# Expert blocks between the last attention tiles: 24 of them planned from the first 16 tiles, the last four tiles routed as one group

## The diff under test

NA goes from 9 to 24. The early plan is made from the first 16 tiles, in slot T - 3 and not T + 4, by VectorE alone (before, TensorE spread the entries over the partitions). The first 24 blocks use eight row buffers of their own, three of them in the tile of x's transpose; `wo` moves to the upper half of `w1_raw`. SyncE loads the first ten blocks while the last tiles run, ScalarE the others. On TensorE blocks 0 and 1 stand in and right behind slot T + 2, blocks 2 to 5 between slots T + 4 and T + 5. VectorE interleaves them with its own last slots, and the second part of the table is made in three pieces between blocks. The last four tiles are one routing group rather than three and one, and GpSimd's sends of these tiles stand one by one between its block steps. The tails of the experts are padded by ScalarE rather than SyncE. The last two tiles' head outputs are transposed into another bank (`ps_last`). The second part of the table, which is only indented and cut in three functions, is left out here.

```diff
         XR, XS, AHEAD = 11, 4, 4
-        EARLY_ROWS = [4, 5, 6, 7, 8, 10, 9, 4, 5]
-        LATE_ROWS = [0, 1, 2, 3, 6, 7, 8, 10, 9, 4, 5]
-        row_buf = EARLY_ROWS + [LATE_ROWS[k % XR] for k in range(NB - len(EARLY_ROWS))]
+        EARLY_ROWS = [11, 12, 13, 7, 4, 8, 5, 6]
+        LATE_ROWS = [0, 1, 2, 3, 9, 10] + EARLY_ROWS
+        row_buf = [EARLY_ROWS[b % 8] if b < 24 else LATE_ROWS[(b - 24) % 14] for b in range(NB)]
...
-        GROUPS = [(t, U) for t in range(0, T - U, U)] + [(T - U, GT), (T - GT, GT - 1), (T - 1, 1)]
+        GROUPS = [(t, U) for t in range(0, T - U, U)] + [(T - U, GT), (T - GT, GT)]
...
-        TAB, PLAN, NA = 20, 20, 9
+        TAB, PLAN, NA, SP_LOADS = 20, 11, 24, 10
...
-            slots(sp, slot)
-
-            sp.wait_ge(kv_ready, T)
-            sp.dma_start(wo, d["wo"]).then_inc(wo_in, 16)
-            for half in range(2):
+            def load(b):
+                row_buffer_free(sp, b)
+                src = sp.value_load(tab_row[0:1, bass.ds(b, 1)], min_val=0, max_val=ROWS - BR)
+                sp.dma_start(xrow[row_buf[b]], routed_x[bass.ds(src, BR)]).then_inc(xrow_in[row_buf[b]], 16)
+            def load_biases(half):
                 sp.wait_ge(scores_ready, T - 1 + half)
                 for e in range(half * E // 2, (half + 1) * E // 2):
                     sp.dma_start(b1[:, e], d["b1"][e]).then_inc(b1_in, 16)
+            def turn(b):
+                if b < XS:
+                    sp.wait_ge(y_ready, T - XS + b + 1)
+                sp.wait_ge(x_hi_done, b + 1)
+                sp.wait_ge(x_lo_done, b + 1)
+                if b >= XS:
+                    sp.wait_ge(hidden_ready, 2 * (b - XS + 1))
+                sp.dma_start_transpose(xts[:, b % XS], xsplit[:, b % XS]).then_inc(xts_in[b % XS], 16)
+            some_slots(slot, 0, T + 1)
+            sp.wait_ge(kv_ready, T)
             sp.wait_ge(a_step, PLAN)
             for s in range(TOPK):
                 for n in range(GT):
-                    sp.wait_ge(sent[s][n], 16 * (NG - 2))
+                    sp.wait_ge(sent[s][n], 16 * (RING // GT))
+            load(0)
+            load(1)
+            load(2)
+            sp.wait_ge(w1_lo_done, W1C * E)
+            sp.dma_start(wo, d["wo"]).then_inc(wo_in, 16)
+            load_biases(0)
+            sp.wait_ge(sprod_ready, T)
+            load(3)
+            turn(0)
+            load_biases(1)
+            turn(1)
+            sp.wait_ge(vprod_ready, T - 1)
+            load(4)
+            sp.wait_ge(exp_ready, T)
+            load(5)
+            turn(2)
             sp.wait_ge(vprod_ready, T)
-            sp.wait_ge(sprod_ready, T)
-            sp.wait_ge(exp_ready, T)
-            sp.wait_ge(ot_ready, T)
...
-            steps(block_slot, 0, LAST)
+            for b in range(6, SP_LOADS):
+                load(b)
+            for b in range(3, NB):
+                turn(b)
             for b in range(NB - 4, NB):
                 g_out_done(sp, b)
...
+                if m * U + j == T + 2:
+                    steps(block_slot, 4, 4)
...
+                    if b == 1:
+                        pe.wait_ge(diff_ready, T)
+                        pe.wait_ge(lat_copied, T)
+                        pe.wait_ge(ot_copied, T - 2)
...
-            some_slots(slot, 0, T + 4)
-            pe.wait_ge(a_step, 14)
-            pe.wait_ge(diff_ready, T)
-            for k in range(2):
-                mm = pe.matmul(ps_s[:, k * P:(k + 1) * P], ones[:], diag[:, k], start=True, stop=True)
-            mm.then_inc(a_mm, 1)
-            some_slots(slot, T + 5, T + U)
-            steps(block_slot, 0, 4)
+            some_slots(slot, 0, T + 2)
+            steps(block_slot, 5, 5)
+            some_slots(slot, T + 3, T + 4)
+            steps(block_slot, 6, 9)
+            some_slots(slot, T + 5, T + 6)
+            steps(block_slot, 10, 15)
             pe.wait_ge(table_step, TAB - 2)
             for k in range(2):
                 mm = pe.matmul(ps_r[:, k * P:(k + 1) * P], ones[:], diag[:, k], start=True, stop=True)
             mm.then_inc(tab_mm, 1)
-            steps(block_slot, 5, LAST)
+            steps(block_slot, 16, LAST)
...
+                if m * U + j == T + 4:
+                    steps(block_slot, 4, 5)
...
             def block_slot(m, j, steady):
                 i = m * 3 + j
-                if i == NA - 2:
+                if 10 <= i < 10 + E:
+                    act.wait_ge(table_step, 1)
+                    pad_tail(act, i - 10)
+                b = i + AHEAD
+                if b == NA:
                     act.wait_ge(tails_padded, 16 * (E + NB - USED))
                     for s in range(TOPK):
                         for n in range(GT):
                             act.wait_ge(sent[s][n], 16 * NG)
                     act.wait_ge(table_step, TAB)
-                for b in range(NA, NA + 3) if i == NA - 2 else [i + AHEAD]:
-                    if i >= NA - 2 and b < NB:
-                        row_buffer_free(act, b)
-                        src = act.value_load(tab_row[0:1, bass.ds(b, 1)], min_val=0, max_val=ROWS - BR)
-                        act.dma_start(xrow[row_buf[b]], routed_x[bass.ds(src, BR)]).then_inc(xrow_in[row_buf[b]], 16)
-
-                b, jb, live, past = block_of(m, j, 1, steady)
+                if SP_LOADS <= b < NB:
+                    row_buffer_free(act, b)
+                    src = act.value_load(tab_row[0:1, bass.ds(b, 1)], min_val=0, max_val=ROWS - BR)
+                    act.dma_start(xrow[row_buf[b]], routed_x[bass.ds(src, BR)]).then_inc(xrow_in[row_buf[b]], 16)
+                b, jb, live, past = block_of(m, j, 0, steady)
                 if live:
...
-            some_slots(slot, 0, T + 5)
+            some_slots(slot, 0, T + 1)
             steps(block_slot, 0, 2)
-            some_slots(slot, T + 6, T + U)
+            some_slots(slot, T + 2, T + 3)
             act.activation(warm[:], mhalf[:], ACT.Sigmoid)
-            act.wait_ge(w2_in, 16 * LATE_LOADS)
-            steps(block_slot, 3, LAST)
+            steps(block_slot, 3, 3)
+            some_slots(slot, T + 4, T + 5)
+            steps(block_slot, 6, 6)
+            some_slots(slot, T + 6, T + 6)
+            steps(block_slot, 7, LAST)
...
-                if at == T + 4:
-                    send_seconds(T - U, GT)
-                    pool.wait_ge(vprod_ready, T - 1)
-                    pool.tensor_copy(twin[:, :, D:D + 1], second[:, T - GT:T, 0:1]).then_inc(id_set, 1)
...
-                b, jb, live, past = block_of(m, j, 1, steady)
+                b, jb, live, past = block_of(m, j, 0, steady)
...
-            some_slots(slot, 0, T + 5)
+            some_slots(slot, 0, T + 1)
+            steps(block_slot, 0, 2)
+            some_slots(slot, T + 2, T + 3)
+            steps(block_slot, 3, 3)
+            some_slots(slot, T + 4, T + 4)
+            steps(block_slot, 4, 5)
+            some_slots(slot, T + 5, T + 5)
+            send_seconds(T - U, GT)
+            pool.wait_ge(vprod_ready, T - 1)
+            pool.tensor_copy(twin[:, :, D:D + 1], second[:, T - GT:T, 0:1]).then_inc(id_set, 1)
             pool.memset(mhalf3[:], -0.5).then_inc(const_set, 1)
             pool.wait_ge(const_set, 2)
-            pool.wait_ge(w2_in, 16 * LATE_LOADS)
             pool.wait_ge(id_set, copies + 1)
-            steps(block_slot, 0, 2)
-            for t in range(T - GT, T - 1):
-                send_first(t)
-            steps(block_slot, 3, 3)
-            for t in range(T - GT, T - 1):
-                send_twin(t)
-            steps(block_slot, 4, 4)
+            steps(block_slot, 6, 7)
+            send_first(T - 4)
+            steps(block_slot, 8, 8)
+            send_first(T - 3)
+            steps(block_slot, 9, 10)
+            send_first(T - 2)
+            steps(block_slot, 11, 11)
             send_first(T - 1)
+            steps(block_slot, 12, 13)
+            send_twin(T - 4)
+            steps(block_slot, 14, 14)
+            send_twin(T - 3)
+            steps(block_slot, 15, 16)
+            send_twin(T - 2)
+            steps(block_slot, 17, 17)
             send_twin(T - 1)
-            steps(block_slot, 5, LAST)
+            steps(block_slot, 18, LAST)
...
             def plan_early_blocks():
...
+                first_row = ids[:, 0:NA].rearrange("p (k o) -> p k o", o=1).broadcast_to([P, NA, E])
+                plan(dve.tensor_tensor(count_a[:], run[:], base8[:], ALU.subtract))
+                plan(dve.tensor_scalar(full_i[:], count_a[:], -BR, None, ALU.bitwise_and))
+                plan(dve.tensor_copy(full[:], full_i[:]))
+                plan(dve.tensor_tensor_scan(rows_to[:], ones[:, 0:E], full[:], 0.0, ALU.mult, ALU.add), then=False)
+                plan(dve.tensor_scalar(spare[:], full[:], -1.0, float(CAP), ALU.mult, ALU.add))
+                plan(dve.tensor_tensor(passed_a[:], first_row, rows_to[:].rearrange("p (o e) -> p o e", o=1).broadcast_to([P, NA, E]),
+                                       ALU.is_ge))
```

(107 more changed lines are left out.)

48 lines of the change are left out of this document (16 added, 32 removed).

## What the kernel has to compute

```python
q = rope(heads(x @ Wq + bq)); k, v = split(heads((x @ Wdown + bdown) @ Wup + bup)); k = rope(k)
att = softmax(einsum('bthd,btgd->bthg', q, k) / sqrt(Dh))
x = layernorm(x + einsum('bthg,btgd->bthd', att, v) @ Wout + bout)
val, idx = top_k(softmax(x @ Wg.T), 2); val = val / (val.sum(-1) + 1e-9)
comb = (one_hot(idx) * val[..., None]).sum(-2)
for e in range(8):
    a, b = split(x @ W1[e].T + b1[e])
    out = out + ((a * sigmoid(b)) @ Wo.T + bo) * comb[..., e]
return layernorm(x + out)
```

## Where the time went without the edit

| | before |
|---|---|
| median of 3 runs | 714.82 us |
| lowest, highest | 712.76, 715.57 us |
| the profiled execution: its own time | 716.41 us |
| the profiled execution: span of the trace | 714.6 us |
| busy over the span, TensorE matmul | 627.9 us (88%) |
| busy, VectorE | 607.7 us (85%) |
| busy, GpSimd | 525.1 us (73%) |
| busy, ScalarE | 268.5 us (38%) |
| mean granted TensorE clock | 0.948 |

### Profiler output for the unedited kernel

One profiled execution on the slowest core, in us unless ns is written; L12 is line 12 of the kernel. 1 busy time (PEld: TensorE's weight loads), 2 busy tenths in 40 slices (PEclk: granted clock), 3 DMA queues, 4 the chain that ended last, 5 costly groups with the idle time before them and its releaser, 6 DMA issues.

```text
span 714.6 us, 12185 instructions
## 1 busy us (share of the span) xinstructions
PE 627.9 (88%) x3209; PEld 444.9 (62%) x3209; DVE 607.7 (85%) x948; ACT 268.5 (38%) x748; POOL 525.1 (73%) x450
## 2 busy tenths in 40 slices
PE   6999999999998999988697228699999999939994
PEld 5788888878886887876585123244444444418883
DVE  2799999999998999988999955598988888837994
ACT  2224353343433342523242241344444334313554
POOL 3687968869899998989786564577776766638671
PEclk9999999999999999999999558899999999978998
DMA  6220200202112112121116346678777878559952
GB/s 213 82 73 17 89 30 15 89 23 85 63 46 104 45 45 104 46 102 32 44 53 231 121 129 171 152 195 206 195 204 200 187 196 206 165 184 389 375 201 89
DMA packets 86928, 92.86 MB, mean 130 GB/s; under 512 B 45229, under 2 KB 69549, under 8 KB 85838
## 3 DMA queue, kind: packets, MB, share of 16 engines
q1 hardware_dynamic: 64606, 52.08, 25.4%
q0 software_dynamic: 8816, 27.21, 10.7%
q10 hardware_dynamic: 13440, 12.79, 7.1%
HBM read 49.50 MB, written 33.24 MB: 116 GB/s over the span
## 4 chain that ended last, share of the span: by engine, by line
PE 31%; POOL 25%; issue 24%; DMA 8%; DVE 8%; SPq 2%; POOLq 1%; ACT 1%; ACTq 1%; DVEq 0%
PE ps_s L549 12%; POOL sprod L921 9%; POOL routed_g L974 4%; POOL w_raw L1000 4%; DMA xtok<-w_raw 3%; DVE ps_o L1215 3%; POOL routed_x L874 3%; POOL w_lo L935 3%; PE ps_kv L650 2%; PE ps_q L650 2%; DMA sprod<-routed_g 2%; PE ps_t L650 2%; PE ps_s L650 2%; PE ps_q L584 2%; PE ps_kv L596 2%
## 5 line engine op out<-in xcount | busy, mean ns | idle before, releaser
L921 POOL TENSOR_TENSOR sprod<-qt,kv 128x4096 f32<-128x4096 f32 (+1 forms) x32 | 222.3, 6947 | 37.5 <-ACT kv L764 28.0
L549 PE MATMUL ps_s<-sprod,eye 128*128 128x256 f32 x1024 | 234.3, 388 | 12.0 <-POOL sprod L921 8.4
L549 PEld LDWEIGHTS ps_s<-sprod,eye 128*128 128x128 f32 x1024 | 197.1, 195 | 46.4 <-POOL sprod L921 11.2
L1215 DVE TENSOR_REDUCE ps_o<-vprod 128x256 f32<-128x4096 f32 x32 | 141.3, 4416 | 0.0
L1158 DVE TENSOR_TENSOR vprod<-ps_p,kv 128x4096 f32<-128x4096 f32 x32 | 141.2, 4413 | 0.0
L974 POOL DMA_INDIRECT routed_g<-vprod,row_id x71 | 70.6, 994 | 23.4 <-issue 12.9
L874 POOL DMA_INDIRECT routed_x<-x,posi x60 | 60.0, 1000 | 30.0 <-POOL x L891 14.3
L736 ACT COPY ot<-ps_t 128x256 f32<-128x256 f32 x32 | 11.9, 373 | 168.2 <-PE ps_t L568 133.1
L964 POOL TENSOR_TENSOR w_raw<-kv,w_raw 128x256 bf16<-128x256 f32 x45 | 29.9, 664 | 25.6 <-ACT w_raw L812 25.3
L1000 POOL TENSOR_TENSOR w_raw<-sprod 128x512 f32<-128x512 f32 x32 | 39.9, 1267 | 7.1 <-DMA sprod<-routed_g 6.5
L608 PE MATMUL ps_y<-wout,ot 128*128 128x264 f32 x128 | 36.1, 406 | 5.4 <-issue 4.0
(11 more groups left out here) (246 smaller groups left out, 1205.5 us busy)
## 6 DMA issues: line engine op xcount, KB each, us to landing
sprod<-routed_g SPq DMA_DIRECT2D x32, 512.0 KB, 7.9
w_raw<-in_w_dram SPq DMA_DIRECT2D x8, 1024.0 KB, 5.2
kv<-routed_x ACTq DMA_DIRECT2D x40, 129.0 KB, 2.5
xtok<-in_x_dram SPq DMA_DIRECT2D x32, 128.0 KB, 2.1
sprod<-in_b_dram SPq DMA_DIRECT2D x8, 512.0 KB, 6.1
out_dram<-vprod ACTq DMA_DIRECT2D x8, 512.0 KB, 3.6
xt<-in_xT_dram SPq DMA_DIRECT2D x31, 128.0 KB, 2.2
routed_x<-pad SPq DMA_DIRECT2D x15, 129.0 KB, 3.0
```

The lines of the kernel that those rows point to most:

```text
L549: mm = pe.matmul(ps_s[:, 0:HG], eye[:], sprod[:, b, k], start=(k == 0), stop=(k == DH - 1))
L921: pool.tensor_tensor(sprod[:, b, d0:DH].rearrange("p d (h g) -> p d h g", h=H), qr, kr, ALU.mult).then_inc(sprod_ready, 1)
L1215: dve.tensor_reduce(osum, vprod[:], AX.X, ALU.add).then_inc(norm_step, 1)
```

## Timing with the edit

The edit saved 3.1% of the run time.

The changed kernel takes 692.45 us (median; 689.05 to 693.49) where the kernel before, timed beside it, takes 713.79 us: ratio 0.9693, 95% interval 0.9648 to 0.9737. It is faster by 3.1%, some 21 us. The profiled execution has a span of 691.7 us.

A forecast was written before the change was run, and what follows sets the result against it. At the seam a serial chain through VectorE, the last routing and the table bounds the kernel, with no computing engine full. Seven blocks at 2.6 us give 18 us, less 2 for waits: 699 us, range 688 to 711.

The forecast's parts named there:

- the seam: Between attention tiles and expert blocks: a serial chain through VectorE, the last tiles' routing and the table bounds the kernel.
- the two holes on TensorE: TensorE stands from 386.1 to its first block at 428.12 and again before 454.97; the change removes both.
- The second hole: TensorE's wait before the start at 454.97, which the forecast called block 8; the table then need be ready by block 24.
- The plan of 24 blocks: Inside the attention tiles: wider VectorE operations cost 3 us, so VectorE is through with the last heads at 414.
- seven blocks ahead: On VectorE: block 15 done near 462, where block 8 starts before; seven blocks at 2.6 us are 18 us.
- Sixteen blocks and the rest of routing and table: VectorE's work after the last heads: sixteen blocks 37.6 us, last routing, rest of plan and table about 10.
- 2 us more for waits in the new order: At the seam: 2 us taken back from the 18 us gain for waits in the new order.
- GpSimd keeps pace: GpSimd reaches block 15 in about VectorE's time: eight late sends at 1.27 us each, beside 1.9 us a block.
- The last stage is untouched: Behind the blocks, which run at TensorE's pace, the last stage does not change.
- The way to the other side: Block work between the last tiles delays GpSimd's sends and last routing by 20 us: time 720 us; slower had 0.08.

## Looking back

### Why the prediction was right, and where its terms were off

**The main cause.** The change is faster by 20 to 21 us for two reasons. The larger is that blocks run while the last tiles are still routed and the table is still made. With the last routing and the table put in front of all blocks, and the rest of the change kept, the kernel took 703.75 us where the changed one took 692.29 beside it: 11.5 us, of which 8.3 lie in the engines' order behind the last tile (VectorE, TensorE and ScalarE) and the last 3.1, not well separated, in the two blocks between the tiles. This is probably more than the old order costs: that kernel also has TensorE's block 0 behind the table's matmuls, the kernel before ahead of them, and block 0 started 4.0 us later than in the kernel before with 24 early blocks and the `count_a` edit below (425.18 against 421.16). The 24 early blocks are what allows the new order, since the table need not be there before block 24. Put alone into the kernel before, in the change's queues (the pads of the tails moved from SyncE to ScalarE), they gave 5.9 us, through the wait that they remove before block 6.

The smaller reason is the attention tail. The plan's subtraction `count_a` stood for 6.42 us behind GpSimd's operations in slot T - 1; in its new place it stands for 2.29. With nothing changed but one of its operands, taken from PSUM, the kernel before became 6.1 us faster.

The sum can be made from either end, and the ends don't quite meet. From the changed kernel, 11.5 (order) and 6.1 (`count_a`) make 17.6 of the 20.0 us by which it beat the one before on that chip. From the kernel before, `count_a` and the 24 early blocks together gave 12.3 us in another timing, and 7.7 to 9 us are left for the early plan and loads and the order. So the order is worth 8 to 11 us, and some 3 us are not assigned to one part. That the order alone would do, without the early plan and the early loads, is not shown: no run tried it.

Point by point:

- *TensorE is idle at the seam and the seam is a serial chain through VectorE, the routing and the table.* Right in outline: with the table first TensorE waited 12.73 us for VectorE's routing and 4.42 us for its plan before the first block. But the two holes on TensorE that the forecast names were ended by something else in the kernel before. Into the first block the chain runs over the early plan (on VectorE at 415.27), seven loads that SyncE issues one after another (416.79 to 424.15) and a transpose that lands at 427.97. The second hole was put down to the table and the last sends. The table was there at 433.95, but the last of the eight pads, issued by SyncE between its transposes, landed at 446.97, and ScalarE loaded the next rows only then. The change moves these pads too.

- *The plan of 24 blocks adds 3 us to the attention tiles, so VectorE is through at 414 instead of 411.* Wrong in sign. The new plan does take 4.8 us (313.63 to 318.42), but it replaces an operation that cost 6.42 us in a later slot, and the last heads were done at 402.68 instead of 408.20: 5.5 us sooner, not 3 later. (The 411 was read from a row of the gate logits behind the last heads.) The forecast read the plan by its operations and didn't look at the old plan's first one, which stood in the trace with 6.42 us for 128x8 elements.

- *VectorE starts block 8 at 457.87 before, and would be done with block 15 near 462: seven blocks ahead.* The row was block 6. Blocks take the three pairs of banks in turn, and the start at 454.97 is on the pair of blocks 0, 3 and 6; a count of starts gives 6. So the lead was sized two blocks too small, 5.2 us. Block 15 was done at 467.82, where block 6 was done at 461.88 and block 15 at 485.95 before, and block 18 starts 19.5 us sooner (469.48 against 488.99).

- *Sixteen blocks and the rest of routing and table are 47.6 us of VectorE's work, and 2 us more for waits in the new order.* The work was right, the waits far too little. From the last heads to the end of block 15 VectorE was busy for 47.1 of 65.1 us and stood for 18.0. Of these, 1.65, 1.15, 1.06, 3.75 and 2.20 us, 9.8 in all, lie ahead of block 2's second bias, since it has blocks 0 and 1 ahead of the last tile's gate logits, which block 2 waits for (6.02 us on TensorE).

- *GpSimd keeps pace.* Not quite. With sends between its block steps it was busy 24.90 of the 30 us from 440 to 470 and the blocks came at 2.96 us (block 9 at 440.76, block 24 at 485.10), not 2.6. With the 24 early blocks and the PSUM operand on the kernel before, where the sends of the last tiles lie ahead of most blocks, GpSimd was busy 19.79 of the same 30 us and block 9 to block 24 came at 2.81.

- *The last stage is untouched.* Right: 87.3 and 87.5 us from the last block's start to the end.

- *The way to the other side, sends and routing delayed by block work.* It happened in small: the last group's routing ended at 430.06 rather than 425.66. GpSimd stood 4.76 us for it before its first late send (430.91), and ScalarE computed nothing for 3.92 us around its step 10, where it waits for the table's first operation (436.04) and then issues the first pad and a load. What this cost was not measured; the loads of the blocks themselves need the table only from block 24 on.

So 699 us lay inside the range, 6.5 us above the 692.45 measured, and the nearness is partly luck, since large errors cancelled. VectorE began 11.3 us sooner than forecast (heads done at 402.68, not 414), stood 16 us longer than forecast (18.0, not 2), and so was done with block 15 at 467.82, 4 us later than forecast with its waits. Against that stand the two blocks of lead that were not counted. At the end of block 15 the changed kernel was 18.1 us ahead (467.82 against 485.95), where the forecast had 16; the rest of the gain comes behind it, where the forecast had nothing.

One part of the trace's difference stays unexplained: 3.5 us that the blocks behind block 18 gain as small holes for transposes go (138.3 to 134.8 us). In the kernel before with one routing group, the same stretch took 137.9 us, with the PSUM operand alone 136.1, with the 24 early blocks in the change's queues 135.7, and with both of these 134.9. So it doesn't need the new order; no run was made to isolate it. Nor was GpSimd's share in the run with the table first taken apart from VectorE's.

### What to carry to other kernels

Where a phase ends in a chain of small dependent operations, work that doesn't need the chain's result has to be *ahead of the chain in the in-order queues*: here making it possible (24 early blocks, pads in another queue) gave 6 us, and putting it there 8 to 11. Before a wait is taken out, look at what came last in it and at what its queue would issue next: here pads in the queue of the transposes came 13 us after the table, and 24 early blocks whose loads and pads went through that queue gained nothing. And read the durations of the smallest operations, too: one whose time doesn't fit its size, as 6.42 us for 128x8 elements here, can be a wait in disguise.

### What the runs showed of the hardware

A VectorE operation on 128x8 elements with both inputs in SBUF took 6.42 us, from 345.02 to 351.44. It started while GpSimd was in a 7.16 us multiplication and ended with the third GpSimd operation after that one (`rstd` of 0.57 us, two `w_lo` of 2.25 us together, end 351.41). In the changed kernel the same subtraction in another slot took 2.29 us (313.63 to 315.92), again until GpSimd's `w_lo` pair ended (315.89); with one input in PSUM it took 0.15 us at the first place. The recorded duration holds the wait, so no row of waits shows it. The Trainium skill, "SBUF — State Buffer", section "SBUF: two separate sides", says that a VectorE operation with two SBUF inputs and a GpSimd operation that reads SBUF take an exclusive lock on a shared pair of ports, and that the loser blocks. The trace agrees, with 6.42 against 0.15 us, and shows more: VectorE's operation didn't end with the multiplication during which it started, but only with the last of the three GpSimd operations queued behind that.
